# Two expert networks: results scattered to two planes by row numbers that travel with the rows, unrolled tile loops, shared expert from XT

### What does this kernel compute?

```python
# layer 0: 8 experts, 2 chosen by softmax of the router's scores, hidden 512
xf = layernorm(x)
expert(x): x = layernorm(x, g, b)
           x1 = x @ W1 + b1;  x2 = clip(x @ W2 + b2, -20, 20)
           return clip(clip(x1 * silu(x2), -1e4, 1e4) @ Wo + bo, -1e4, 1e4)
x = x + sum over the 2 chosen experts of gate * expert(xf)
# layer 1: 7 routed experts (2 chosen by sigmoid scores) and a shared one, hidden 352
expert(x): return (silu(x @ wg) * (x @ wu)) @ wd
x = x + shared(xn) + sum over the 2 chosen of weight * expert(xn)
```

### What was edited?

A row in the row buffer gets two more values: its gate and its row number in two planes of DRAM (`Cargo`); rows of the buffer that no token fills carry numbers of spare rows. The experts multiply a result tile by the gate on ScalarE and GpSimd scatters it by those numbers. The two planes are then in the order of the tokens and are loaded by plain DMA and added. The tile loops are unrolled, with rings of three (eight for the loaded rows, four for the results). Loads are issued by SyncE. The second network's shared expert reads `XT` directly, 512 tokens at a time, with the hidden values already turned; GpSimd scatters the rows meanwhile.

```diff
+class Cargo:
+    self.planes = nc.dram_tensor(f"{name}_planes", (2 * T * P + self.SPARE, D), F32, kind="Internal").ap()
+    def put_gates(self, dve, gate):
+        dve.tensor_copy(self.rows[:, :, :, self.D], gate[:, :, :]).then_inc(self.gated, 1)
+    def scatter(self, pool, buffer, slot, sent):            # 64 indirect DMAs of 128 rows x 130
...
+class PlaneSum:                                              # replaces Combine ahead of attention
+    def fetch(self, queue):
+        for c in range(self.chunks):
+            for k in range(2):
+                at = (k * T + c * n) * P
+                queue.dma_start(self.got[:, c, k, :, :], self.planes[at:at + n * P, :]...)
+    def add(self, dve, c):
+        dve.wait_ge(self.got_in[c], 32)
+        dve.tensor_tensor(xs, xs, self.got[:, c, 0, :, :], ALU.add)
+        dve.tensor_tensor(xs, xs, self.got[:, c, 1, :, :], ALU.add)
...
 def experts_ln(...):                                        # GpSimd
+                for t in range(NT):
+                    hidden(t)
+                    if t >= 3:
+                        send(t - 3)                         # indirect DMA of o[t] to cargo.planes
...                                                          # TensorE
-                with pe.Fori(0, NT // 2 - 2) as j:
-                    for q in range(2):
-                        T = j * 2 + (q + 2)
-                        e_out = up(T, q, expert(T), False, T - 2)
-                        turn_x(T + 1, 1 - q, j + (2 + q))
-                        down(T - 2, q, e_out)
-                        turn_h(T - 1, 1 - q)
+                def down(t, e):
+                    pe.wait_ge(s["hT_ok"], t + 1)
+                    if t:
+                        pe.wait_ge(s["o_clip"], t)
+                    for c in range(HC):
+                        last = pe.matmul(O[:, :], hT[:, t % NR, c * P:(c + 1) * P], wo[...], ...)
+                for t in range(NT):
+                    chosen.append(pe.value_load(tile_expert[0:1, t:t + 1], ...))
+                    up(t, chosen[t])
+                    if t + 2 < NT:
+                        turn_x(t + 2)
+                    if t:
+                        turn_h(t - 1)
+                    if t >= 2:
+                        down(t - 2, chosen[t - 2])
...                                                          # ScalarE
+                def weigh(t):
+                    act.wait_ge(s["o_clip"], t + 1)
+                    nc.scalar.activation(o[:, t % NO, :], oc[:, t % NR, :], ACT.Identity,
+                                         scale=xs[:, t % NX, D:D + 1]).then_inc(s["o_ok"], 1)
...                                                          # VectorE
-                with dve.Fori(0, NT // 2 - 1) as j:
-                    for q in range(2):
-                        T = j * 2 + (q + 2)
-                        act_in(T, q)
-                        out(T - 2, q, j)
-                        hidden(T - 1, 1 - q)
+                def result(t, e):
+                    dve.wait_ge(s["O_ok"], t + 1)
+                    dve.tensor_tensor(O[:, :], O[:, :], biaso[:, ds(e, 1), :], ALU.add).then_inc(s["o_add"], 1)
+                    dve.wait_ge(s["o_add"], t + 1)
+                    if t >= NR:
+                        dve.wait_ge(s["o_ok"], t - NR + 1)
+                    dve.tensor_scalar(oc[:, t % NR, :], O[:, :], CLIP, -CLIP, ALU.min, ALU.max).then_inc(s["o_clip"], 1)
+                for t in range(NT):
+                    chosen.append(dve.value_load(tile_expert[0:1, t:t + 1], ...))
+                    act_in(t, chosen[t])
+                    if t >= 3:
+                        result(t - 3, chosen[t - 3])
+                    if t:
+                        hidden(t - 1)
...
 def experts_swiglu(...):                                    # TensorE; G, U, O are in PSUM
+                def shared_up(u, c):                        # u: 8 units of 512 tokens, c: 3 parts of the hidden 352
+                    pe.matmul(G[0:h, n % 2, :], wg[:, E - 1, at], tokens, ...)
+                    pe.matmul(U[0:h, n % 2, :], wu[:, E - 1, at], tokens, ...)
+                def shared_down(u):                         # 4 tiles x 3 parts, then VectorE adds O to X
+                for t in range(NT):                         # 70 routed tiles
+                    up(t, chosen[t])
+                    turn_h(t - 1)
+                    turn_x(t + 2)
+                    down(t - 2, chosen[t - 2])
...                                                          # SyncE
+                sp.wait_ge(s["sent"], 16 * 2 * T)
+                for t in range(NT):
+                    sp.dma_start(xs[:, t % NX, :], buffer.dram[t * P:(t + 1) * P, :]).then_inc(x_in[t % NX], 16)
+                for t in range(NT - NO, NT):
+                    landed(sp, t)
+                for c in range(T // STEP):                  # 4 steps: both planes to got, then VectorE adds, then out
...
```

More of the change, by code:

```diff
@@ L141, in _ @@
                     if update is not None:
-                        update.add(dve, range(c * CT, (c + 1) * CT))
+                        update.add(dve, c)
                     dve.tensor_reduce(mean[:, tiles(c)], src[:, tiles(c), :], AX, ALU.add).then_inc(s["summed"], 1)
@@ L191, in _ @@
                 root(NC - 1)
+                if after is not None:
+                    after.duplicate(nc, act, s["normed"], CT)
                 if outT is not None:
@@ L857, in _ @@
                 pe.matmul(total[:, :, :], ones[:, :], both[:, :, :], start=True, stop=True).then_inc(counted, 1)
[L860 to L909, removed]
@@ L1039, in fold, with __init__, open, experts_ln @@
         dve.wait_ge(self.scaled, 2 * E)
-def experts_ln(nc, Zs, Os, tile_expert, ident, experts):
+class PlaneSum:
+    def __init__(self, X, cargo_planes):
+        self.X, self.planes = X, cargo_planes
+    def open(self, room, tiles):
+        self.tiles, self.chunks = tiles, self.X.shape[1] // tiles
+        self.got = room.sb("got", [P, self.chunks, 2, tiles, self.X.shape[2]])
+        self.got_in = [room.sem(f"got_in{c}") for c in range(self.chunks)]
+        self.first, self.second = room.sem("first"), room.sem("second")
+    def fetch(self, queue):
+        T, n = self.X.shape[1], self.tiles
+        for c in range(self.chunks):
+            for k in range(2):
+                at = (k * T + c * n) * P
+                queue.dma_start(self.got[:, c, k, :, :], self.planes[at:at + n * P, :].rearrange("(t p) d -> p t d", p=P)
+                                ).then_inc(self.got_in[c], 16)
+    def add(self, dve, c):
+        dve.wait_ge(self.got_in[c], 32)
+        xs = self.X[:, c * self.tiles:(c + 1) * self.tiles, :]
+        dve.tensor_tensor(xs, xs, self.got[:, c, 0, :, :], ALU.add).then_inc(self.first, 1)
+        dve.wait_ge(self.first, c + 1)
+        dve.tensor_tensor(xs, xs, self.got[:, c, 1, :, :], ALU.add).then_inc(self.second, 1)
+        dve.wait_ge(self.second, c + 1)
+def experts_ln(nc, buffer, cargo, tile_expert, ident, experts):
     E, D, H, HC = experts.E, experts.D, experts.H, experts.HC
@@ new lines, in _, with hidden, send @@
+                for t in range(NT - NO, NT):
+                    landed(sp, t)
+            @block.gpsimd
+            def _(pool):
+                def hidden(t):
+                    pool.wait_ge(s["silu_ok"], t + 1)
+                    pool.wait_ge(s["t1_ok"], t + 1)
+                    pool.tensor_tensor(t1[:, t % NR, :], t1[:, t % NR, :], sl[:, t % NR, :], ALU.mult
+                                       ).then_inc(s["h_ok"], 1)
+                def send(t):
+                    pool.wait_ge(s["o_ok"], t + 1)
+                    pool.indirect_dma_start(cargo.planes, bass.IndirectOffsetOnAxis(
+                        ap=xs[:, t % NX, D + 1:D + 2].bitcast(U32), axis=0), o[:, t % NO, :], None
+                        ).then_inc(o_out[t % NO], 16)
+                for t in range(NT):
+                    hidden(t)
+                    if t >= 3:
+                        send(t - 3)
+                for t in range(NT - 3, NT):
+                    send(t)
+                for t in range(NT - NO, NT):
+                    landed(pool, t)
@@ L1102, in down @@
                     for c in range(HC):
-                        last = pe.matmul(XO[:, q, 256:256 + D], hT[:, q, c * P:(c + 1) * P],
-                                         wo[:, ds(e, 1), c * D:(c + 1) * D], start=(c == 0), stop=(c == HC - 1))
+                        last = pe.matmul(O[:, :], hT[:, t % NR, c * P:(c + 1) * P], wo[:, ds(e, 1), c * D:(c + 1) * D],
+                                         start=(c == 0), stop=(c == HC - 1))
                     last.then_inc(s["O_ok"], 1)
-                def expert(T):
-                    return pe.value_load(tile_expert[0:1, ds(T, 1)], min_val=0, max_val=E - 1)
@@ L1124, in _ @@
-                for T in (NT - 2, NT - 1):
-                    q = T % 2
-                    up(T, q, expert(T), False)
-                    if T + 1 < NT:
```

(251 more changed lines are left out.)

460 lines of the change are left out of this document (249 added, 211 removed).

### Where does the old version spend its time?

One profiled execution on the slowest core, in us unless ns is written; L12 is line 12 of the kernel. 1 busy time (PEld: TensorE's weight loads), 2 busy tenths in 40 slices (PEclk: granted clock), 3 DMA queues, 4 the chain that ended last, 5 costly groups with the idle time before them and its releaser, 6 DMA issues. The chain is left out here.

```text
span 2618.0 us, 42777 instructions
## 1 busy us (share of the span) xinstructions
PE 1933.7 (74%) x12612; PEld 1096.8 (42%) x12613; DVE 1801.6 (69%) x2690; ACT 1232.0 (47%) x2397; POOL 1058.5 (40%) x1372
## 2 busy tenths in 40 slices
PE   3788888743279994037988999899988974989950
PEld 2466666643035552023333333333333333755530
DVE  3477777776269995459888888888888834434433
ACT  2788888841012221114666666666666652222210
POOL 2588888861723334633332332333222202700026
PEclk9889999875689997568999999999999995999985
DMA  5232323332111111154554555454544303311123
GB/s 185 87 94 92 99 92 98 95 119 92 52 29 35 34 36 42 43 175 139 177 158 139 156 163 159 130 157 144 158 139 132 114 9 102 102 45 42 43 58 95
DMA packets 273929, 265.82 MB, mean 102 GB/s; under 512 B 24873, under 2 KB 223082, under 8 KB 273514
## 3 DMA queue, kind: packets, MB, share of 16 engines
q1 hardware_dynamic: 232186, 231.44, 28.8%
q0 software_dynamic: 8192, 16.79, 2.2%
q10 hardware_dynamic: 33392, 15.61, 2.1%
HBM read 155.81 MB, written 107.96 MB: 101 GB/s over the span
## 5 line engine op out<-in xcount | busy, mean ns | idle before, releaser
L2075 ACT ACTIVATE at_prob<-at_T 128x512 f32<-128x512 f32 x1024 | 555.6, 595 | 317.3 <-PE at_T L1989 225.8
L2137 DVE TENSOR_REDUCE at_part<-at_S 128x2 f32<-128x1024 f32 x512 | 616.2, 1221 | 11.0
L372 POOL TENSOR_TENSOR all_XN<-mb_h,mb_Crep 128x1024 f32<-128x1024 f32 x128 | 301.5, 2367 | 74.5 <-DVE mb_h L569 66.7
L2061 PE MATMUL at_AC<-at_prob,a_Vg 128*32 128x512 f32 x2048 | 273.6, 606 | 0.3 <-ACT at_prob L2075 0.2
L1989 PE MATMUL at_T<-all_ident,a_slab 128*128 128x128 f32 x1408 | 224.7, 286 | 0.0
L2135 DVE TENSOR_TENSOR at_S<-at_S,a_slab 128x400 f32<-128x400 f32 (+4 forms) x320 | 153.1, 478 | 85.9 <-PE at_S L1963 67.0
L1989 PEld LDWEIGHTS at_T<-all_ident,a_slab 128*128 128x128 f32 x1408 | 148.8, 141 | 80.1 <-issue 80.1
L1435 DVE TENSOR_TENSOR e_hid<-e_B,e_sl 128x352 f32<-128x352 f32 x102 | 53.5, 524 | 181.9 <-ACT e_sl L1395 181.5
L1176 POOL TENSOR_TENSOR e_hid<-e_t,e_sl 128x512 f32<-128x512 f32 x72 | 91.1, 1265 | 193.9 <-ACT e_sl L1149 193.9
L694 PE MATMUL mb_Y<-all_ident,all_XN 128*128 128x128 f32 x1024 | 147.2, 297 | 27.3 <-POOL all_XN L372 27.1
L465 ACT ACTIVATE mb_ub<-mb_uT,mb_BT 128x256 f32<-128x256 f32 x352 | 149.2, 496 | 38.6 <-DVE mb_uT L533 38.6
(11 more groups left out here) (275 smaller groups left out, 4104.9 us busy)
## 6 DMA issues: line engine op xcount, KB each, us to landing
skew<-at_qe SPq DMA_DIRECT2D x128, 400.0 KB, 3.0
a_slab<-skew SPq DMA_DIRECT2D x128, 400.0 KB, 3.6
mb_Crep<-mamba_bc SPq DMA_DIRECT2D x128, 256.0 KB, 3.2
e_xs<-ffn_rows ACTq DMA_DIRECT2D x174, 64.0 KB, 1.8
ffn_outs<-e_o SPq DMA_DIRECT2D x174, 64.0 KB, 1.5
mb_Brep<-mamba_bc SPq DMA_DIRECT2D x40, 256.0 KB, 3.6
ffn_rows<-all_zero SPq DMA_DIRECT2D x18, 512.0 KB, 5.3
a_Q<-qk_parts SPq DMA_DIRECT2D x64, 96.0 KB
```

Of the source, the lines that this page charges most:

```text
L372: pool.tensor_tensor(hc[:, t % NK, :, :], h[:, t % NH, :, :], Crep[:, t % NC:t % NC + 1, :].broadcast_to([P, C, W]), ALU.mult).then_inc(s[ ...
L2061: last = pe.matmul(AC[STRIP * h:STRIP * (h + 1), :], Vg[:, x // 2 % 2, kt, h, :], prob[:, (32 * x + 4 * p + h) % NPROB, :], start=(p == 0) ...
L2075: nc.scalar.activation(prob[:, g % NPROB, :], T[:, m % 3, :], ACT.Exp).then_inc(s["t_done"], 1)
L2137: dve.tensor_reduce(part[:, q % 2, half, h:h + 2], S[:, n % 2, :, :], AX, ALU.max, negate=True).then_inc(s["s_done"], 1)
```

### How fast was the old version?

| what | value |
|---|---|
| time, median of 3 runs | 2619.78 us (2615.39 to 2622.47) |
| the profiled execution's own time | 2619.69 us |
| its span in the profile | 2618.0 us |
| TensorE busy | 1933.7 us (74%) |
| VectorE busy | 1801.6 us (69%) |
| ScalarE busy | 1232.0 us (47%) |
| GpSimd busy | 1058.5 us (40%) |
| mean granted clock of TensorE | 0.883 of full |

### What did the forecast say?

Time was set by the first experts' serial VectorE-TensorE loop, gathers issued every 1.25 us, and the second experts' row scatters. 2619.8 + 46 - 47 - 57 - 15 - 10 = 2537 us, range 2500 to 2575.

### Faster or slower?

The kernel now needs 3.5% less time.

The kernel takes 2526.96 us (median of 4 runs, 2526.37 to 2532.12), against 2621.12 us (2615.39 to 2624.33) for the kernel before on the same chip: a ratio of 0.9647 (0.9626 to 0.9669). The profiled execution's span is 2525.3 us; mean granted clock 0.901.

A forecast was written before the change was run, and what follows sets the result against it.

The forecast's parts named there:

- The collections: Gathers ahead of attention and at the end, one every 1.25 us, replaced by plain loads: 47 us and 57 us less.
- 187 GB/s: Loading the two planes, 4 MB, at the page's best rate was put at about 22 us.
- The first experts: First expert network: each tile becomes one serial loop of VectorE and TensorE, 72 tiles times 0.65 costing about 46 us.
- the earlier order had no such loop: First expert network: the kernel before was said to have no serial loop through down, result, additions and up.
- the sum of the loop: First expert tile: up 1.12, additions and clip 1.75, result about 0.55, down about 0.9, hand-overs 0.1: estimated 4.4 us.
- VectorE's clip: First expert network: clip of the result, 1.04 us while GpSimd works, expected at about 0.23 when reading PSUM.
- The second network's shared expert: 32 shared tiles take 97 us; reading XT, TensorE needs about 66, but row scatters about 78: 15 us less.
- The second network's routed tiles: Second expert network: unrolled, 70 routed tiles of about 3.05 us should lose 0.15 us each: 10 us less.

### Why was the prediction right in total and wrong in three of its terms?

The kernel became 94 us faster (2621.12 to 2526.96 us) because two slow collections of results went, and the second expert network got quicker, against a loss of 88.2 us in the first. Below, the up product is a tile times its expert's first weights, the down product the hidden values times the last ones. The largest part is the collections: token results used to be fetched by 64 GpSimd gathers, one every 1.25 us, twice. The stretch up to the end of attention fell by 53.6 us and the end by 64.0, together 117.6 us. With only the gathers put back at the end, over the very rows that the plain loads read, the kernel took 2591.89 us, 64.9 us more than the changed one. That shows it for the end; the stretch ahead of attention was not undone, but has the same 64 gathers in the trace (1020.1 to 1100.8 us before).

The Trainium skill, DMA: Bandwidth & Descriptors, section SWDGE vs HWDGE vs iDMA, has software on GpSimd compute a descriptor pair for each piece of such a transfer, while plain ones from SyncE have theirs made by hardware. The trace fits this: each gather of 64 KB has GpSimd busy for 0.944 us, with 0.30 us to the next, and the plain loads take no time of GpSimd.

Point by point:

- **The collections, -47 and -57 us forecast.** Right in cause, a little small: -53.6 and -64.0. The end was reckoned at 187 GB/s, called the page's best (the page's best slice is 185; 187 is a window of 20 us); over the last 25 us loads and stores together moved 252.
- **The first experts, +46 us forecast.** Right in its mechanism, too small in its size. TensorE's down product of tile t-2 waits for a result that VectorE takes only behind the additions of tile t, which need TensorE's up product of that tile. So the two engines take turns. The prediction says that the earlier order had no such loop; VectorE took additions, result and hidden values in the same order before. What is new is the wait: result tiles had two places in PSUM, `XO`, and now have one, `O`, so a down product has to wait until VectorE has clipped the result before it. A second place was not tried. With VectorE's result moved ahead of these additions, and nothing else, the kernel took 2400.36 us, 126.6 less than the changed one, and the 71 tiles 227.4 us, 41.5 less than in the kernel before; so without the loop the change would have gained in this network too. With the scatters of that network replaced by plain stores it took 2522.68, so they were not the cause. A tile takes 5.03 us, not 4.4, and the loss is 88.2 us. The step that failed is the sum of the loop. Up to VectorE's first addition it is 1.27 us where 1.12 was put, the additions and the clips take 2.28 (2.30 was put), the hand-over to TensorE 0.24 (0.1), and from the down product to the next up matmul it is 1.28, not 0.9. That 0.9 is what it takes where TensorE doesn't wait: in the reordered kernel down product and up matmul start 0.89 us apart (854.31 and 855.20). Behind a wait the down product runs out (1.13 us) and 0.15 us of issue follow. That the read of the next expert's number is exposed there is likely, but wasn't tried.
- **VectorE's clip, 1.04 us forecast to fall to 0.23.** It fell to 0.29 in PSUM, and what held the tile up was now the loop above. The Trainium skill, SBUF — State Buffer, section SBUF: two separate sides, says that GpSimd and certain VectorE operations lock each other out of a shared port for a whole instruction. The trace before agrees: the clip in SBUF took 1.04 us while GpSimd multiplied and 0.23 once GpSimd was done (at 1012.23 us).
- **The second network's shared expert, -15 us forecast.** Too large: about -7. The prediction reckoned its 32 tiles at the routed tiles' 3.05 us, 97 us in all. In the trace a shared tile takes 2.56 us, and ScalarE waits 5.5 us for the row scatters ahead of the last ones, so that the part took 92.6 us (first scatter at 2214.4, first routed gate matmul at 2307.05). After the change it takes 85.6. As forecast, the scatters set that: they take 79.6 us, and TensorE stands idle for 19.1 us until the first load behind them has landed.
- **The second network's routed tiles, -10 us forecast.** Too small: about -53. This is the larger step that failed, "unrolled, 70 routed tiles should lose 0.15 us each": they fell from 3.08 to 2.31 us, 0.77 each. The prediction gives no source for the 0.15. TensorE's busy share of 92% (36.76 of 40 us) before may suggest that only 8% can go, but it doesn't bound the gain: the two matmuls of an up product are recorded with 0.85 us in the slow tiles and with 0.76 in the fast ones. With TensorE's tiles put back into a hardware loop of eight tiles (with two places a ring in place of three, which by themselves made no tile slower) a tile took 2.71 us, 27.0 us more in all. A second read of the expert number alone added 0.13 us a tile and 11.8 us. So about half of the gain, 0.40 us, is shown to be TensorE's queue, freed of loop turns, computed addresses and register reads. In the kernel before, the shared tiles, in a loop of the same kind but with no number to read, took 2.56 us against 3.08. That puts about 0.5 of the 0.77 us down to reading the number and addressing by it, though no run changed this alone. The other 0.25 were not settled: the turns of the loop, the order of the products and the copies that moved to ScalarE are the candidates.

The misses of the two networks were 42 us and 35 us in opposite directions and nearly cancelled, so that 2537 us came within 10 us of 2527 by luck and not by the sizes of its terms.

### What carries over to other kernels?

When two in-order engines are re-paired, write down for each wait which earlier instruction of the other engine stands in front of the signal; a wait on an old tile's result closes a loop if that result is queued behind the newest tile's work. Here that wait came in when the result buffer between the engines went from two places to one. Where rows can be put in order as they are written, within a loop that has idle time on GpSimd, reading them back is a few plain transfers in place of dozens of gathers. A busy share of 92% doesn't bound a gain. Compare the starts of neighbouring matmuls with those of the same matmuls where the queue is fed.

### What was not expected of the hardware?

- In a hardware loop of eight tiles, with addresses, counts and the expert's number read by the loop's register, TensorE's tile took about 2.6 us against 2.31 unrolled, and a round about 0.9 us on top, at a granted clock of 1.00. A second read at a fixed address cost 0.13 us a tile.
- In the kernel before, a loop of two tiles a turn took 2.56 us a tile where the expert was fixed and 3.08 where its number was read twice, with the same matmuls.
- Behind a semaphore wait, the same down product was followed by its successor 1.28 us later, against 0.89 us where TensorE had not waited.
- Rings of three bought neither loop anything: 2.31 us and 5.03 to 5.05 us a tile with two places as with three.
